# Two identities folded into a weight product, and half of the input loaded on a second DMA queue

## The chip, the cores and the metric

The kernel runs on one core of one Trainium2 chip. The metric is the time of one launch on the device in microseconds (us). Three runs of the kernel before gave 75.98, 76.18 and 76.68 us; the median is 76.18 us. Smaller is better.

## The reference

There are 1024 tokens (32 x 32) of 512 features. Two layers with a residual each are applied, one a mixture of low-rank experts, the other a low-rank term picked per token:

```
# layer 0: top 2 of 8 experts, rank 16 each
logits = x @ Wr.T + 5 * one_hot(language id)
gates  = softmax over the top 2 of logits, 0 elsewhere
y = x + x @ W0.T + 2 * sum_e gates[e] * (x @ A[e].T) @ B[e].T
# layer 1: one of 5 labelers (3 occur), rank 32 each
z = y + y @ W1.T + 0.5 * (y @ lora_A[labeler]) @ lora_B_w.T
```

## The kernel before, in words

Both layers are linear but for the gates, so the kernel multiplies weights with weights first. With L = [W0 | B] (512 x 640, called l) and R = W1.T (512 x 512, called r), both cut into K = 4 slices of 128 rows of the summed dimension, it builds three products:

- M = (I + W0)T (I + W1)T, of four blocks of 128 x 512 in PSUM banks 0 to 3, and C = B (I + W1)T in bank 4. They come from one loop over the four slices k: `bank[j] += l[k, block j] * r[k]` for j in 0 to 4. The kernel before adds one identity to the diagonal block of r (`add_eye`, L302) and the other afterwards: `m_out` (L361) adds r itself to the finished bank.
- N = (I + W0)T A1 for the narrow labelers' weights, five blocks of 160 columns (`labelers_weights`, L501), in banks 5, 6, 7, 5, 6. `n_out` (L347) adds a1_raw for the identity.

Then come eight narrow products of 128 tokens each with [A | Wr | N] (`narrow`, 296 columns), which give the experts' inner products, the logits and the labelers' inner products. Then come the wide products `x * M` in nine blocks (`wide`), each with the experts' and the labelers' terms, an eviction by ScalarE or VectorE, and a store.

Every operand of a matmul is split into two float32r parts, a high one (ScalarE, `hi`, L213) and a low one, raw minus high (VectorE, `lo`, L300), and each product is three matmuls: hi*hi, hi*lo, lo*hi. So each slice has to land, get its identity from VectorE, pass through ScalarE and through VectorE again before TensorE can use all of it.

Everything is issued by hand. Each engine runs the list that is written for it, in that order, and semaphores join the lists. All loads are on the queue of SyncE (SP) in program order: slice 0 in two pieces (L181, L182), slices 1 and 2 (L184), a1_raw (L186), slice 3 (L184), then the first half of the tokens of x in four pieces (L189), the narrow weights aw_raw (L191), the ids, and the second half of x. PE is TensorE, PEld its weight loads, DVE VectorE, ACT ScalarE.

TensorE starts with ten matmuls on zeros (WARMUPS, SHORT_WARMUPS), which depend on no load. `labelers_weights(3)` writes the bank that `labelers_weights(0)` used, so it waits until `n_full[0]` has been read out of it (L503).

Of the kernel before, what the change touches and what calls it, by code (L numbers as in the profile page):

```python
# [8 lines left out]
ALU = mybir.AluOpType  # L9
# [9 lines left out]
def build(nc, x, ids, lr, aw, a1t, b1, out):  # L19
# [6 lines left out]

    K, T = x.shape[1], x.shape[2]
# [16 lines left out]
    WARMUPS, SHORT_WARMUPS = 7, 3  # L44
    assert D == 512 and N == 512 and ER == P and E == 8 and NB == K + 1

    with ExitStack() as ctx:
# [3 lines left out]
        def sem(name):  # L51
            return ctx.enter_context(nc.semaphore(name))
# [55 lines left out]
        FIRST, SPLIT = 2 * P, LW - 2 * P  # L108

        def r_raw(k, a=0, b=D):  # L110
            base = SPLIT if k == 0 else LW
            return lr_raw[:, k, base + a:base + b]
# [6 lines left out]
        def n_bank(j):  # L119
            return bank[5 + j % 3]  # L120
# [13 lines left out]
        l0_lo_ok, r0_hi_ok, r0_lo_ok = sem("l0_lo_ok"), sem("r0_hi_ok"), sem("r0_lo_ok")  # L134
# [8 lines left out]
        m_done, m_full_ok, m_hi_ok, m_lo_ok = sem("m_done"), sem("m_full_ok"), sem("m_hi_ok"), sem("m_lo_ok")  # L143
# [34 lines left out]
        @block.sync  # L178
        def _(sp):

            sp.dma_start(lr_raw[:, 0, SPLIT + HALF:LW + D], lr[:, 0, SPLIT + HALF:LW + D]).then_inc(first_in, 16)  # L181
            sp.dma_start(lr_raw[:, 0, 0:SPLIT + HALF], lr[:, 0, 0:SPLIT + HALF]).then_inc(rest_in, 16)  # L182
            for k in range(1, K):
                sp.dma_start(lr_raw[:, k, :], lr[:, k, :]).then_inc(lr_in[k], 16)  # L184
                if k == 2:
                    sp.dma_start(a1_raw[:, :, :], a1t).then_inc(a1_in, 16)  # L186
            for c in range(CH):
                for k in range(K):
                    sp.dma_start(xy[:, k, toks(c)], x[:, k, toks(c)]).then_inc(x_in[c][k], 16)  # L189
                if c == 0:  # L190
                    sp.dma_start(aw_raw[:, :, :], aw).then_inc(aw_in, 16)  # L191
                    sp.dma_start(ids_sb[:, :, :], ids).then_inc(ids_in, 16)
            sp.dma_start(b1_raw[:, :], b1).then_inc(b1_in, 16)

            for n, (c, o, s, b) in enumerate(BLOCKS):
                sp.wait_ge(out_ok[n], 1)
                sp.dma_start(out[:, o, s], xy[:, o, s]).then_inc(stored, 16)
            sp.wait_ge(stored, 16 * len(BLOCKS))
# [12 lines left out]
        def _(act):  # L211
            def hi(out_, in_, ok):
                act.activation(out_, in_, ACT.Copy).then_inc(ok, 1)  # L213

            act.wait_ge(top_exp_set, 1)
# [3 lines left out]
            hi(r_hi[:, 0, HALF:D], r_raw(0, HALF, D), r0_hi_ok)  # L219
            act.wait_ge(rest_in, 16)  # L220
            hi(l_hi[:, 0, FIRST:LW], l0_rest, l0_rest_hi_ok)
            act.wait_ge(eye_ok, 1)
            hi(r_hi[:, 0, 0:HALF], r_raw(0, 0, HALF), r0_hi_ok)
            for k in range(1, K):
                act.wait_ge(eye_ok, k + 1)
                hi(r_hi[:, k, :], r_raw(k), r_hi_ok)
                act.wait_ge(lr_in[k], 16)
                hi(l_hi[:, k, :], l_raw(k), l_hi_ok)
                if k == 2:
                    act.wait_ge(a1_in, 16)  # L230
                    hi(a1_split[:, :, 0, :], a1_raw[:, :, :], a1_hi_ok)

            for c in range(CH):
                for k in range(K):
                    act.wait_ge(x_in[c][k], 16)
                    hi(x_hi[:, k, toks(c)], xy[:, k, toks(c)], x_hi_ok)
                if c == 0:
                    act.wait_ge(aw_in, 16)
                    hi(nw_hi[:, :, 0:AW], aw_raw[:, :, :], aw_hi_ok)

            for j in range(K):
                act.wait_ge(n_full_ok, j + 1)
                hi(nw_hi[:, j, AW:NW], n_full[:, j, :], n_hi_ok)
            act.wait_ge(n_full_ok, NB)
            hi(d_split[:, 0, :], n_full[:, K, :], n_hi_ok)

            def m_half(j):
                act.wait_ge(m_full_ok, j + 1)
                hi(m_hi[:, j, :], r_raw(j), m_hi_ok)
# [22 lines left out]
            m_half(0)  # L272
            m_half(1)
# [24 lines left out]
        def _(dve):  # L298
            def lo(out_, full, hi_, ok):
                dve.tensor_tensor(out_, full, hi_.bitcast(F32), ALU.subtract).then_inc(ok, 1)  # L300

            def add_eye(k):  # L302
                dve.wait_ge(lr_in[k] if k > 0 else rest_in, 16)
                diagonal = r_raw(k, k * P, (k + 1) * P)
                dve.tensor_tensor(diagonal, diagonal, ident[:, :], ALU.add).then_inc(eye_ok, 1)
# [11 lines left out]
            lo(l_lo[:, 0, FIRST:LW], l0_rest, l_hi[:, 0, FIRST:LW], l0_lo_ok)  # L317
            dve.wait_ge(r0_hi_ok, 2)
# [13 lines left out]
            def x_half(c, ks):  # L332
                for k in ks:
# [7 lines left out]
            dve.wait_ge(iota_set, 1)  # L341
            dve.wait_ge(ids_in, 16)
            dve.tensor_tensor(lang_hot[:, :, :], iota_e[:, :].unsqueeze(1).to_broadcast([P, TILES, E]),
                              ids_sb[:, 0, :].unsqueeze(2).to_broadcast([P, TILES, E]), ALU.is_equal).then_inc(hot_set, 1)
            dve.tensor_tensor(lab_hot[:, :, :], iota_e[:, 0:L].unsqueeze(1).to_broadcast([P, TILES, L]),
                              ids_sb[:, 1, :].unsqueeze(2).to_broadcast([P, TILES, L]), ALU.is_equal).then_inc(hot_set, 1)
            dve.wait_ge(hot_set, 2)  # L347
            dve.tensor_scalar(lang_bias[:, :, :], lang_hot[:, :, :], LANG_BIAS, None, ALU.mult).then_inc(masks_ready, 1)
            dve.tensor_scalar(lab_mask[:, :, :], lab_hot[:, :, :], LABELER_SCALING, None, ALU.mult).then_inc(masks_ready, 1)

            def n_out(j):
                dve.wait_ge(n_done, j + 1)
                if j < K:
                    dve.tensor_tensor(n_part[:, j, :], n_bank(j)[:, 0:LR], a1_raw[:, j, :], ALU.add).then_inc(n_part_ok, 1)
                else:
                    dve.tensor_copy(n_part[:, j, :], n_bank(j)[:, 0:LR]).then_inc(n_part_ok, 1)
                dve.wait_ge(n_part_ok, j + 1)
                dve.tensor_tensor(n_full[:, j, :], n_bank(j)[:, LR:2 * LR], n_part[:, j, :], ALU.add).then_inc(n_full_ok, 1)
# [37 lines left out]
            m_half(3)  # L396
            dve.wait_ge(masks_ready, 2)
# [94 lines left out]
        def _(pe):  # L492
# [85 lines left out]
            first, rest = range(2), range(2, NB)  # L578
            low_half0, high_half0 = slice(0, HALF), slice(HALF, D)
            pe.wait_ge(l0_first_hi_ok, 1)  # L580
            pe.wait_ge(r0_hi_ok, 1)
            for j in first:
                mm(bank[j][:, high_half0], l_hi[:, 0, blk(j)], r_hi[:, 0, high_half0], start=True)
# [20 lines left out]
            for j in range(NB):  # L604
                mm(bank[j][:, low_half0], l_hi[:, 0, blk(j)], r_lo[:, 0, low_half0])
# [115 lines left out]
```

## Time and profile before

| | |
|---|---|
| median of 3 runs | 76.18 us |
| the profiled execution's own time | 76.69 us |
| its span, first to last instruction | 74.5 us |
| TensorE busy | 70.1 us (94%) |
| VectorE busy | 45.8 us (61%) |
| ScalarE busy | 26.0 us (35%) |
| read from HBM, written | 5.27 MB, 2.10 MB |

The profile shows one execution. Its own time is 2.19 us more than its span and 0.51 us more than the median of the three runs. PE busy is not PE at its peak, since matmuls are pipelined; what counts is where PE starts, how far apart its matmuls start, and where it sits idle.

### The profile page before, as it was taken

How to read it: one execution, taken by the hardware profiler on the slowest of the kernel's cores; microseconds unless marked ns; L12 is line 12 of the kernel's file. 1: busy time of each engine (PE TensorE's matmuls, PEld its weight loads, DVE VectorE, ACT ScalarE, POOL GpSimd, SP SyncE). 2: the span in 40 equal slices, each digit the busy share in tenths (PEclk: the TensorE clock that was granted, in tenths of full speed). 3: DMA queues.
4: the chain of work that ended last, by engine and by line, in shares of the span. 5: the costliest groups of instructions: out<-in, count | busy, mean ns of one | idle time of the engine just before them, and what ended most of it. 6: DMA issues, size and time to landing. Idle time of an engine off the chain costs nothing.

```text
span 74.5 us, 1049 instructions
## 1 busy us (share of the span) xinstructions
PE 70.1 (94%) x394; PEld 61.1 (82%) x394; DVE 45.8 (61%) x123; ACT 26.0 (35%) x51; POOL 0.8 (1%) x8
## 2 busy tenths in 40 slices
PE   4999899999799999999999999999999999999960
PEld 1389688889698899999998988878888888888950
DVE  0091589999998998339705999973439970213200
ACT  6260698996242846223233300005041000305020
POOL 4000000000000000000000000000000000000000
PEclk9999999999999999999999999999999999999999
DMA  0998999981000000000000000000006900000842
GB/s 11 308 326 323 382 357 398 400 273 57 0 0 0 0 0 0 0 0 4 0 9 0 0 0 0 0 0 0 0 0 242 330 0 0 0 0 0 323 169 70
DMA packets 3716, 7.42 MB, mean 100 GB/s; under 512 B 544, under 2 KB 800, under 8 KB 3712
## 3 DMA queue, kind: packets, MB, share of 16 engines
q1 hardware_dynamic: 3712, 7.37, 27.7%
q8 instruction: 3, 0.05, 0.3%
q14 instruction: 1, 0.01, 0.0%
HBM read 5.27 MB, written 2.10 MB: 99 GB/s over the span
## 4 chain that ended last, share of the span: by engine, by line
PE 70%; DMA 11%; ACT 7%; DVE 5%; SPq 3%; issue 1%
PE ps L494 68%; DMA lr_raw<-in_lr 11%; ACT x_hi L213 4%; DVE x_lo L300 3%; PE ps L547 1%; PE ps L534 1%; SPq L184 1%; DVE nw_lo L300 1%; ACT r_hi L213 1%; ACT l_hi L213 1%; ACT nw_hi L213 1%; SPq L186 1%; SPq L182 1%; ACT xy L270 1%; SPq L181 1%
## 5 line engine op out<-in xcount | busy, mean ns | idle before, releaser
L494 PE MATMUL ps<-x_hi,m_hi 128*128 128x512 f32 (+1 forms) x36 | 13.5, 375 | 0.0
L494 PE MATMUL ps<-x_hi,m_lo 128*128 128x512 f32 (+1 forms) x36 | 13.2, 367 | 0.0
L494 PE MATMUL ps<-x_lo,m_hi 128*128 128x512 f32 (+1 forms) x36 | 13.2, 366 | 0.0
L494 PE MATMUL ps<-nw_hi,x_hi 128*128 128x296 f32 x32 | 9.6, 301 | 0.0
L494 PE MATMUL ps<-nw_lo,x_hi 128*128 128x296 f32 x32 | 9.6, 299 | 0.0
L494 PE MATMUL ps<-nw_hi,x_lo 128*128 128x296 f32 x32 | 9.5, 298 | 0.0
L494 PEld LDWEIGHTS ps<-x_hi,m_lo 128*128 128x128 f32 x36 | 6.8, 188 | 1.2
L494 PEld LDWEIGHTS ps<-x_lo,m_hi 128*128 128x128 f32 x36 | 6.8, 189 | 1.0
L494 PEld LDWEIGHTS ps<-x_hi,m_hi 128*128 128x128 f32 x36 | 6.8, 188 | 1.0
L494 PE MATMUL ps<-r_hi,l_hi 128*128 128x512 f32 (+1 forms) x25 | 7.0, 381 | 0.4 <-ACT l_hi L213 0.4
L213 ACT ACTIVATE lowT<-ps 96x512 fp32r<-96x512 f32 x2 | 1.2, 594 | 16.8 <-PE ps L547 16.8
L494 PE MATMUL ps<-r_lo,l_hi 128*128 128x512 f32 (+1 forms) x25 | 6.4, 356 | 0.0
L470 DVE COPY xy<-ps 128x512 f32<-128x512 f32 (+1 forms) x4 | 2.4, 622 | 6.3 <-PE ps L494 6.3
L494 PE MATMUL ps<-r_hi,l_lo 128*128 128x512 f32 (+1 forms) x22 | 6.3, 383 | 0.0
L494 PEld LDWEIGHTS ps<-nw_lo,x_hi 128*128 128x128 f32 x32 | 6.0, 189 | 0.0
L494 PEld LDWEIGHTS ps<-nw_hi,x_hi 128*128 128x128 f32 x32 | 6.0, 188 | 0.0
L494 PEld LDWEIGHTS ps<-nw_hi,x_lo 128*128 128x128 f32 x32 | 6.0, 189 | 0.0
L253 ACT ACTIVATE hb<-ps 128x296 f32<-128x296 f32 x8 | 3.3, 418 | 7.4 <-PE ps L494 7.4
L270 ACT ACTIVATE xy<-ps 128x512 f32<-128x512 f32 (+1 forms) x5 | 2.6, 553 | 9.3 <-PE ps L494 9.3
L494 PEld LDWEIGHTS ps<-r_hi,l_hi 128*128 128x128 f32 x25 | 4.7, 217 | 1.0 <-issue 0.5
L494 PEld LDWEIGHTS ps<-r_lo,l_hi 128*128 128x128 f32 x25 | 4.6, 201 | 0.6
L300 DVE TENSOR_TENSOR x_lo<-xy,x_hi 128x512 fp32r<-128x512 f32 x8 | 5.1, 686 | 0.0
(85 smaller groups left out, 115.2 us busy)
## 6 DMA issues: line engine op xcount, KB each, us to landing
xy<-in_x SPq DMA_DIRECT2D x8, 256.0 KB, 7.6
out<-xy SPq DMA_DIRECT2D x7, 256.0 KB, 2.4
lr_raw<-in_lr SPq DMA_DIRECT2D x3, 576.0 KB, 7.0
lr_raw<-in_lr SPq DMA_DIRECT2D x1, 320.0 KB, 3.1
a_raw<-in_a1t SPq DMA_DIRECT2D x1, 320.0 KB, 7.3
aw_raw<-in_aw SPq DMA_DIRECT2D x1, 272.0 KB, 7.7
lr_raw<-in_lr SPq DMA_DIRECT2D x1, 256.0 KB, 2.8
out<-xy SPq DMA_DIRECT2D x2, 128.0 KB, 1.7
```

The lines of the kernel that those rows point to most:

```text
L181: sp.dma_start(lr_raw[:, 0, SPLIT + HALF:LW + D], lr[:, 0, SPLIT + HALF:LW + D]).then_inc(first_in, 16)
L182: sp.dma_start(lr_raw[:, 0, 0:SPLIT + HALF], lr[:, 0, 0:SPLIT + HALF]).then_inc(rest_in, 16)
L184: sp.dma_start(lr_raw[:, k, :], lr[:, k, :]).then_inc(lr_in[k], 16)
L186: sp.dma_start(a1_raw[:, :, :], a1t).then_inc(a1_in, 16)
L213: act.activation(out_, in_, ACT.Copy).then_inc(ok, 1)
L253: act.activation(hb[:, t, :], h_bank(t)[:, 0:NW], ACT.Copy).then_inc(hb_ok, 1)
L270: act.activation(xy[:, o, s], acc(n), ACT.Copy).then_inc(out_ok[n], 1)
L300: dve.tensor_tensor(out_, full, hi_.bitcast(F32), ALU.subtract).then_inc(ok, 1)
L470: dve.tensor_copy(xy[:, o, s], acc(n)).then_inc(out_ok[n], 1)
L494: return nc.tensor.matmul(to, stationary, moving, start=start, stop=stop)
L534: last = nc.tensor.transpose(bank[4 + c][:, blk(i)], hb[:, t, 0:ER], ident[:, :])
L547: last = nc.tensor.transpose(bank[4][0:3 * R1, blk(i)], low_x3[:, t, :, :].rearrange("p h r -> p (h r)"), ident[:, :])
```

## The change

It makes these edits:

- `add_eye` adds the identity to the diagonal block of both l and r, in one VectorE instruction over two blocks of 128 columns. `m_out` is gone: the high and low parts of M are taken straight from the bank. `n_out` becomes a plain copy on ScalarE, and VectorE keeps the second addition.
- The four pieces of the first half of x and the narrow weights are issued by ScalarE on its own queue, ahead of its table load. SP issues the ids and then the second half of x behind slice 3.
- Of slice 0, the piece that comes first holds blocks 3 and 4 of l where it held 0 and 1. ScalarE takes their high parts in two instructions, and VectorE the high part of the right half of r.
- The comparisons that make the masks move on VectorE from before N to after M.
- The high parts of the second half of x are taken on ScalarE after N, around the first of M.
- Two of the three short warm-up matmuls go.

```diff
-    WARMUPS, SHORT_WARMUPS = 7, 3
+    WARMUPS, SHORT_WARMUPS = 7, 1
...
-        FIRST, SPLIT = 2 * P, LW - 2 * P
+        FIRST = range(NB - 2, NB)
+        SPLIT = LW - 2 * P
...
         def _(sp):
...
-            for c in range(CH):
-                for k in range(K):
-                    sp.dma_start(xy[:, k, toks(c)], x[:, k, toks(c)]).then_inc(x_in[c][k], 16)
-                if c == 0:
-                    sp.dma_start(aw_raw[:, :, :], aw).then_inc(aw_in, 16)
-                    sp.dma_start(ids_sb[:, :, :], ids).then_inc(ids_in, 16)
+            sp.dma_start(ids_sb[:, :, :], ids).then_inc(ids_in, 16)
+            for k in range(K):
+                sp.dma_start(xy[:, k, toks(1)], x[:, k, toks(1)]).then_inc(x_in[1][k], 16)
...
+            for k in range(K):
+                act.dma_start(xy[:, k, toks(0)], x[:, k, toks(0)]).then_inc(x_in[0][k], 16)
+            act.dma_start(aw_raw[:, :, :], aw).then_inc(aw_in, 16)
             act.wait_ge(top_exp_set, 1)
             act.activation(warm[:, :], top_exp[:, 0, 0:1], ACT.Exp).then_inc(warmed, 1)
 
             act.wait_ge(first_in, 16)
-            hi(r_hi[:, 0, HALF:D], r_raw(0, HALF, D), r0_hi_ok)
+            for j in FIRST:
+                hi(l_hi[:, 0, blk(j)], l0_first[:, (j - FIRST[0]) * P:(j - FIRST[0] + 1) * P], l0_first_hi_ok)
             act.wait_ge(rest_in, 16)
-            hi(l_hi[:, 0, FIRST:LW], l0_rest, l0_rest_hi_ok)
             act.wait_ge(eye_ok, 1)
-            hi(r_hi[:, 0, 0:HALF], r_raw(0, 0, HALF), r0_hi_ok)
+            hi(l_hi[:, 0, 0:SPLIT], l0_rest, l0_rest_hi_ok)
+            hi(r_hi[:, 0, 0:HALF], r_raw(0, 0, HALF), r0_low_hi_ok)
...
+            def n_out(j):
+                act.wait_ge(n_done, j + 1)
+                act.activation(n_part[:, j, :], n_bank(j)[:, 0:LR], ACT.Copy).then_inc(n_part_ok, 1)
...
             def m_half(j):
-                act.wait_ge(m_full_ok, j + 1)
-                hi(m_hi[:, j, :], r_raw(j), m_hi_ok)
+                act.wait_ge(m_done, j + 1)
+                hi(m_hi[:, j, :], bank[j], m_hi_ok)
...
             def add_eye(k):
                 dve.wait_ge(lr_in[k] if k > 0 else rest_in, 16)
-                diagonal = r_raw(k, k * P, (k + 1) * P)
-                dve.tensor_tensor(diagonal, diagonal, ident[:, :], ALU.add).then_inc(eye_ok, 1)
+                blocks = lr_raw[:, k, :].rearrange("p (b c) -> p b c", c=P)
+                both = blocks[:, 0:4:3, :] if k == 0 else blocks[:, k:k + NB + 1:NB, :]
+                dve.tensor_tensor(both, both, ident[:, :].unsqueeze(1).to_broadcast([P, 2, P]), ALU.add).then_inc(eye_ok, 1)
...
-            def m_out(j):
-                dve.wait_ge(m_done, j + 1)
-                dve.tensor_tensor(r_raw(j), bank[j], r_raw(j), ALU.add).then_inc(m_full_ok, 1)
-
             def m_half(j):
                 dve.wait_ge(m_hi_ok, j + 1)
-                lo(m_lo[:, j, :], r_raw(j), m_hi[:, j, :], m_lo_ok)
-
-            x_half(1, range(0, 2))
+                lo(m_lo[:, j, :], bank[j], m_hi[:, j, :], m_lo_ok)
+
             n_out(0)
```

SP's queue, as its instructions stand in the program before (xy is the input x, lr_raw holds l and r, a_raw is a1_raw):

```order
L181 DMA lr_raw<-in_lr 128x512
L182 DMA lr_raw<-in_lr 128x640
L184 DMA lr_raw<-in_lr 128x1152 x2
L186 DMA a_raw<-in_a1t 128x640
L184 DMA lr_raw<-in_lr 128x1152
L189 DMA xy<-in_x 128x512 x4
L191 DMA aw_raw<-in_aw 128x544
L192 DMA ids_sb<-in_ids 128x16
L189 DMA xy<-in_x 128x512 x4
```

Of these, the first group of four from in_x and the one from in_aw are no longer on this queue; in_ids now stands right behind the last lr_raw, ahead of the second group from in_x.

ScalarE at the start of the program, after:

```order
L216 DMA xy<-in_x 128x512 x4
L217 DMA aw_raw<-in_aw 128x544
L219 ACT_TABLE_LOAD
L219 ACTIVATE warm<-top_exp 128x1
L212 ACTIVATE l_hi<-lr_raw 128x128 x2
L212 ACTIVATE l_hi<-lr_raw 128x384
L212 ACTIVATE r_hi<-lr_raw 128x256
L212 ACTIVATE r_hi<-lr_raw 128x512
```

Five loads have left SP's queue and stand ahead of everything else that ScalarE does.

VectorE between the first half of x and the second block of N, before (n_part and n_full are the two steps of N's sum out of PSUM):

```order
L300 TENSOR_TENSOR x_lo<-xy,x_hi 128x512 x4
L300 TENSOR_TENSOR nw_lo<-aw_raw,nw_hi 128x4x136
L343 TENSOR_TENSOR lang_hot<-iota_e,ids_sb 128x64
L345 TENSOR_TENSOR lab_hot<-iota_e,ids_sb 128x40
L348 TENSOR_SCALAR lang_bias<-lang_hot 128x64
L349 TENSOR_SCALAR lab_mask<-lab_hot 128x40
L300 TENSOR_TENSOR x_lo<-xy,x_hi 128x512 x2
L354 TENSOR_TENSOR n_part<-ps,a_raw 128x160
L358 TENSOR_TENSOR n_full<-ps,n_part 128x160
```

Here the first n_part is last, behind the masks and two pieces of x_lo.

The same place on VectorE, after:

```order
L313 TENSOR_TENSOR x_lo<-xy,x_hi 128x512 x4
L313 TENSOR_TENSOR nw_lo<-aw_raw,nw_hi 128x4x136
L357 TENSOR_TENSOR n_full<-ps,n_part 128x160 x2
L313 TENSOR_TENSOR nw_lo<-n_full,nw_hi 128x160
L357 TENSOR_TENSOR n_full<-ps,n_part 128x160
L313 TENSOR_TENSOR nw_lo<-n_full,nw_hi 128x160
```

Seven instructions have left the stretch between nw_lo and the first n_full: four of the masks, two of x_lo, and n_part, which ScalarE now does.

## Rows read from the trace of the kernel before

**Rows 1.** The page: busy time of each engine.

```profile
PE 70.1 (94%) x394; PEld 61.1 (82%) x394; DVE 45.8 (61%) x123; ACT 26.0 (35%) x51; POOL 0.8 (1%) x8
```

**Rows 2.** Chain that ended last, from slice 3 on: start us, us, what.

```profile
3.06 8.23 DMA lr_raw<-in_lr
...
19.87 18.91 PE ps L494 x127
```

**Rows 3.** Waits of PE: engine, line, waited for: us in total, times, longest.

```profile
PE ps L494 <- DVE n_full L358: 0.5, 1, 0.5
PE ps L494 <- ACT l_hi L213: 0.4, 1, 0.4
```

**Rows 4.** Timeline of SP's issues: start us, us, queue, line, transfer.

```profile
0.74 0.38 SPq L181 DMA_DIRECT2D lr_raw<-in_lr  x1
1.17 0.42 SPq L182 DMA_DIRECT2D lr_raw<-in_lr  x1
1.64 0.90 SPq L184 DMA_DIRECT2D lr_raw<-in_lr  x2
3.53 3.46 SPq L189 DMA_DIRECT2D xy<-in_x  x4
```

**Rows 5.** Page, DMA issues: KB each, median us from issue to landing.

```profile
xy<-in_x SPq DMA_DIRECT2D x8, 256.0 KB, 7.6
...
lr_raw<-in_lr SPq DMA_DIRECT2D x3, 576.0 KB, 7.0
...
aw_raw<-in_aw SPq DMA_DIRECT2D x1, 272.0 KB, 7.7
```

**Rows 6.** Stretches: bounds us, length, busy by engine, clock, DMA share, GB/s.

```profile
4.16:9.20 5.04, 4.73 (x30) 4.39 (x28) 2.73 (x8) 2.20 (x4) 0.00 (x0) 1.00 0.98 348
12.50:15.90 3.40, 3.40 (x16) 2.81 (x15) 3.40 (x6) 3.40 (x7) 0.00 (x0) 1.00 1.06 392
```

**Rows 7.** Timeline, slice 1 from its landing to TensorE: start us, us, engine.

```profile
7.53 0.29 DVE L305 TENSOR_TENSOR lr_raw<-lr_raw,ident 128x128 f32<-128x128 f32 x1 [1.60 <-DMA lr_raw<-in_lr]
9.26 1.38 PE L494 MATMUL ps<-r_hi,l_hi 128*128 128x512 f32 x5 [0.37 <-ACT l_hi L213]
```

**Rows 8.** Timeline, TensorE's later slices, and N where it stalls.

```profile
12.75 1.29 PE L494 MATMUL ps<-r_hi,l_hi 128*128 128x512 f32 x5
17.14 0.78 PE L494 MATMUL ps<-a_split,l_hi 128*128 128x320 f32 x4
18.16 0.78 PE L494 MATMUL ps<-a_split,l_hi 128*128 128x320 f32 x4
19.87 0.85 PE L494 MATMUL ps<-a_split,l_hi 128*128 128x320 f32 x4 [0.52 <-DVE n_full L358]
```

**Rows 9.** Timeline, VectorE from slice 3 to the first n_part.

```profile
11.31 0.29 DVE L305 TENSOR_TENSOR lr_raw<-lr_raw,ident 128x128 f32<-128x128 f32 x1 [0.49 <-DMA lr_raw<-in_lr]
14.33 2.49 DVE L300 TENSOR_TENSOR x_lo<-xy,x_hi 128x512 fp32r<-128x512 f32 x4
16.73 0.72 DVE L300 TENSOR_TENSOR nw_lo<-aw_raw,nw_hi 128x544 fp32r<-128x544 f32 x1
19.14 0.32 DVE L354 TENSOR_TENSOR n_part<-ps,a_raw 128x160 f32<-128x160 f32 x1
```

**Rows 10.** Timeline, the start: table load, zeros, and the first matmuls on data.

```profile
0.73 1.28 ACT L216 ACT_TABLE_LOAD   x1 [0.73 <-PEq L714]
0.99 3.49 PE L494 MATMUL ps<-zeros 128*128 128x512 bf16 x10 [0.99 <-DVE zeros L307]
4.23 0.78 PE L494 MATMUL ps<-r_hi,l_hi 128*128 128x256 f32 x2
6.60 0.76 PE L494 MATMUL ps<-r_hi,l_hi 128*128 128x256 f32 x5
```

**Rows 11.** Groups by shape: line engine op, shapes, count, busy us, mean ns.

```profile
L300 DVE TENSOR_TENSOR l_lo<-lr_raw,l_hi 128x256 fp32r<-128x256 f32 x1 | 0.4, 419 | 0.0
L369 DVE TENSOR_TENSOR lr_raw<-ps,lr_raw 128x512 f32<-128x512 f32 x4 | 2.6, 684 | 0.0
```

More of the change, by code:

```diff
@@ L133, in build @@
         l0_first_hi_ok, l0_rest_hi_ok = sem("l0_first_hi_ok"), sem("l0_rest_hi_ok")
-        l0_lo_ok, r0_hi_ok, r0_lo_ok = sem("l0_lo_ok"), sem("r0_hi_ok"), sem("r0_lo_ok")
+        r0_high_hi_ok, r0_low_hi_ok = sem("r0_high_hi_ok"), sem("r0_low_hi_ok")
+        l0_lo_ok, r0_lo_ok = sem("l0_lo_ok"), sem("r0_lo_ok")
         l_hi_ok, l_lo_ok, r_hi_ok, r_lo_ok = sem("l_hi_ok"), sem("l_lo_ok"), sem("r_hi_ok"), sem("r_lo_ok")
@@ L142, in build @@
                                                           sem("n_hi_ok"), sem("n_lo_ok"))
-        m_done, m_full_ok, m_hi_ok, m_lo_ok = sem("m_done"), sem("m_full_ok"), sem("m_hi_ok"), sem("m_lo_ok")
+        m_done, m_hi_ok, m_lo_ok = sem("m_done"), sem("m_hi_ok"), sem("m_lo_ok")
         c_hi_ok, c_lo_ok = sem("c_hi_ok"), sem("c_lo_ok")
@@ L226, in _ @@
                 hi(r_hi[:, k, :], r_raw(k), r_hi_ok)
-                act.wait_ge(lr_in[k], 16)
                 hi(l_hi[:, k, :], l_raw(k), l_hi_ok)
@@ L231, in _, with x_half, n_half @@
                     hi(a1_split[:, :, 0, :], a1_raw[:, :, :], a1_hi_ok)
-            for c in range(CH):
-                for k in range(K):
+            def x_half(c, ks):
+                for k in ks:
                     act.wait_ge(x_in[c][k], 16)
                     hi(x_hi[:, k, toks(c)], xy[:, k, toks(c)], x_hi_ok)
[L237 to L241, printed above, removed]
+            def n_out(j):
+                act.wait_ge(n_done, j + 1)
+                act.activation(n_part[:, j, :], n_bank(j)[:, 0:LR], ACT.Copy).then_inc(n_part_ok, 1)
+            def n_half(j):
                 act.wait_ge(n_full_ok, j + 1)
-                hi(nw_hi[:, j, AW:NW], n_full[:, j, :], n_hi_ok)
-            act.wait_ge(n_full_ok, NB)
-            hi(d_split[:, 0, :], n_full[:, K, :], n_hi_ok)
+                hi(nw_hi[:, j, AW:NW] if j < K else d_split[:, 0, :], n_full[:, j, :], n_hi_ok)
+            x_half(0, range(K))
+            act.wait_ge(aw_in, 16)
+            hi(nw_hi[:, :, 0:AW], aw_raw[:, :, :], aw_hi_ok)
+            n_out(0)
+            for j in range(1, NB):
+                n_out(j)
+                n_half(j - 1)
+            n_half(K)
+            x_half(1, range(0, 2))
             def m_half(j):
-                act.wait_ge(m_full_ok, j + 1)
-                hi(m_hi[:, j, :], r_raw(j), m_hi_ok)
+                act.wait_ge(m_done, j + 1)
+                hi(m_hi[:, j, :], bank[j], m_hi_ok)
             def h_out(t):
@@ L272, in _ @@
             m_half(0)
+            x_half(1, range(2, K))
             m_half(1)
@@ L303, in add_eye @@
                 dve.wait_ge(lr_in[k] if k > 0 else rest_in, 16)
-                diagonal = r_raw(k, k * P, (k + 1) * P)
-                dve.tensor_tensor(diagonal, diagonal, ident[:, :], ALU.add).then_inc(eye_ok, 1)
+                blocks = lr_raw[:, k, :].rearrange("p (b c) -> p b c", c=P)
+                both = blocks[:, 0:4:3, :] if k == 0 else blocks[:, k:k + NB + 1:NB, :]
+                dve.tensor_tensor(both, both, ident[:, :].unsqueeze(1).to_broadcast([P, 2, P]), ALU.add).then_inc(eye_ok, 1)
             dve.memset(zeros[:, :], 0.0).then_inc(zeros_set, 1)
             dve.wait_ge(first_in, 16)
-            dve.tensor_copy(l_hi[:, 0, 0:FIRST], l0_first).then_inc(l0_first_hi_ok, 1)
-            dve.wait_ge(r0_hi_ok, 1)
+            dve.tensor_copy(r_hi[:, 0, HALF:D], r_raw(0, HALF, D)).then_inc(r0_high_hi_ok, 1)
+            dve.wait_ge(r0_high_hi_ok, 1)
             lo(r_lo[:, 0, HALF:D], r_raw(0, HALF, D), r_hi[:, 0, HALF:D], r0_lo_ok)
-            dve.wait_ge(l0_first_hi_ok, 1)
-            lo(l_lo[:, 0, 0:FIRST], l0_first, l_hi[:, 0, 0:FIRST], l0_lo_ok)
+            dve.wait_ge(l0_first_hi_ok, 2)
+            lo(l_lo[:, 0, SPLIT:LW], l0_first, l_hi[:, 0, SPLIT:LW], l0_lo_ok)
             dve.wait_ge(ident_set, 2)
@@ L316, in _ @@
             dve.wait_ge(l0_rest_hi_ok, 1)
-            lo(l_lo[:, 0, FIRST:LW], l0_rest, l_hi[:, 0, FIRST:LW], l0_lo_ok)
-            dve.wait_ge(r0_hi_ok, 2)
+            lo(l_lo[:, 0, 0:SPLIT], l0_rest, l_hi[:, 0, 0:SPLIT], l0_lo_ok)
+            dve.wait_ge(r0_low_hi_ok, 1)
             lo(r_lo[:, 0, 0:HALF], r_raw(0, 0, HALF), r_hi[:, 0, 0:HALF], r0_lo_ok)
@@ L339, in _ @@
             lo(nw_lo[:, :, 0:AW], aw_raw[:, :, :], nw_hi[:, :, 0:AW], aw_lo_ok)
[L341 to L349, printed above, removed]
-            def n_out(j):
[L352 to L356, printed above, removed]
+            def n_out(j):
                 dve.wait_ge(n_part_ok, j + 1)
@@ L385, in _ @@
             n_half(4)
-            m_out(0)
-            m_out(1)
+            x_half(1, range(0, 2))
+            m_half(0)
             x_half(1, range(2, K))
-            m_out(2)
-            m_out(3)
-            m_half(0)
             m_half(1)
@@ L396, in _ @@
             m_half(3)
+            dve.wait_ge(iota_set, 1)
+            dve.wait_ge(ids_in, 16)
+            dve.tensor_tensor(lang_hot[:, :, :], iota_e[:, :].unsqueeze(1).to_broadcast([P, TILES, E]),
+                              ids_sb[:, 0, :].unsqueeze(2).to_broadcast([P, TILES, E]), ALU.is_equal).then_inc(hot_set, 1)
+            dve.tensor_tensor(lab_hot[:, :, :], iota_e[:, 0:L].unsqueeze(1).to_broadcast([P, TILES, L]),
+                              ids_sb[:, 1, :].unsqueeze(2).to_broadcast([P, TILES, L]), ALU.is_equal).then_inc(hot_set, 1)
+            dve.wait_ge(hot_set, 2)
+            dve.tensor_scalar(lang_bias[:, :, :], lang_hot[:, :, :], LANG_BIAS, None, ALU.mult).then_inc(masks_ready, 1)
+            dve.tensor_scalar(lab_mask[:, :, :], lab_hot[:, :, :], LABELER_SCALING, None, ALU.mult).then_inc(masks_ready, 1)
             dve.wait_ge(masks_ready, 2)
@@ L575, in _ @@
                 mm(bank[7][:, 0:P], z, z, start=True, stop=True)
[L578 to L583, printed above, removed]
+            rest = range(FIRST[0])
+            low, high = slice(0, HALF), slice(HALF, D)
+            pe.wait_ge(r0_high_hi_ok, 1)
+            for j in FIRST:
+                pe.wait_ge(l0_first_hi_ok, j - FIRST[0] + 1)
+                mm(bank[j][:, high], l_hi[:, 0, blk(j)], r_hi[:, 0, high], start=True)
             pe.wait_ge(r0_lo_ok, 1)
-            for j in first:
-                mm(bank[j][:, high_half0], l_hi[:, 0, blk(j)], r_lo[:, 0, high_half0])
+            for j in FIRST:
+                mm(bank[j][:, high], l_hi[:, 0, blk(j)], r_lo[:, 0, high])
             pe.wait_ge(l0_lo_ok, 1)
-            for j in first:
-                mm(bank[j][:, high_half0], l_lo[:, 0, blk(j)], r_hi[:, 0, high_half0])
+            for j in FIRST:
+                mm(bank[j][:, high], l_lo[:, 0, blk(j)], r_hi[:, 0, high])
             pe.wait_ge(l0_rest_hi_ok, 1)
             for j in rest:
-                mm(bank[j][:, high_half0], l_hi[:, 0, blk(j)], r_hi[:, 0, high_half0], start=True)
+                mm(bank[j][:, high], l_hi[:, 0, blk(j)], r_hi[:, 0, high], start=True)
             for j in rest:
-                mm(bank[j][:, high_half0], l_hi[:, 0, blk(j)], r_lo[:, 0, high_half0])
-            pe.wait_ge(r0_hi_ok, 2)
+                mm(bank[j][:, high], l_hi[:, 0, blk(j)], r_lo[:, 0, high])
+            pe.wait_ge(r0_low_hi_ok, 1)
             for j in range(NB):
-                mm(bank[j][:, low_half0], l_hi[:, 0, blk(j)], r_hi[:, 0, low_half0])
-            for j in first:
-                mm(bank[j][:, low_half0], l_lo[:, 0, blk(j)], r_hi[:, 0, low_half0])
+                mm(bank[j][:, low], l_hi[:, 0, blk(j)], r_hi[:, 0, low])
+            for j in FIRST:
+                mm(bank[j][:, low], l_lo[:, 0, blk(j)], r_hi[:, 0, low])
             pe.wait_ge(l0_lo_ok, 2)
@@ L604, in _ @@
             for j in range(NB):
-                mm(bank[j][:, low_half0], l_hi[:, 0, blk(j)], r_lo[:, 0, low_half0])
+                mm(bank[j][:, low], l_hi[:, 0, blk(j)], r_lo[:, 0, low])
             for k in range(1, K - 1):
@@ L702 @@
     lr = np.concatenate([left, w1t], 2)
-    lr[:, 0] = np.concatenate([left[:, 0, 2 * P:], w1t[:, 0], left[:, 0, :2 * P]], 1)
+    lr[:, 0] = np.concatenate([left[:, 0, :-2 * P], w1t[:, 0], left[:, 0, -2 * P:]], 1)
     b1 = np.asarray(inputs["L1_cond_lora_B_w"]).T
```

## The prediction

> **What bounds the kernel now.** I read the page first: TensorE is busy 94% of the span, and VectorE and ScalarE 61 and 35% [rows 1]. Then the chain that ended last: it comes from the load of slice 3, and from 19.87 us on it is TensorE without a break, 18.91 us in its first piece alone [rows 2]. The waits of PE give all it loses on the way: 0.4 us before slice 1, for the high part of l, and 0.5 us in N, for n_full [rows 3]. So the time is the moment at which TensorE has the weights, plus its own stream. That stream is the same in both programs but for two short matmuls on zeros. From slice 1 on the stream has one hole: the rounds of N start 1.02 us apart (17.14 to 18.16), and the fourth starts 1.71 us after the third [rows 8], so the hole is worth **0.7 us**. The start of slice 1 is set by a load: it lands at 7.53, gets its identity then, and reaches TensorE at 9.26 [rows 7], 1.73 us later.
>
> The next question is what sets the landings. In 4.16 to 9.20 the DMA engines are 98% busy at 348 GB/s, in 12.50 to 15.90, where x in pieces of 256 KB comes, 1.06 at 392 GB/s [rows 6]. They have nothing left to give. x isn't wanted before slice 3 is split, and it is no part of a wait of TensorE [rows 3].
>
> **The change part by part.** All sums are made on the profiled execution, 76.69 us with its span of 74.5; the median of the runs, 76.18, is 0.51 lower, and I carry a difference over as it is.
>
> *The second queue.* SP issues one transfer each 0.43 to 0.47 us: 0.74, 1.17, 1.64, up to 3.53 for the seventh [rows 4]. ScalarE is free to issue from 0.73, where its table load starts now [rows 10]. At that pace three pieces of x are out when SP issues slice 1 at 1.64. If both queues share the same busy engines transfer for transfer, 3 x 262 kB = 786 kB [rows 5] move before slice 1 is complete that moved after it before, which at 392 GB/s [rows 6] is 2.0 us. No row shows two queues at once, so this is an estimate, and its ends are these: 0, if ScalarE's transfers only take time that the others leave, and all five transfers ahead, 4 x 262 + 279 = 1327 kB [rows 5] at 348 GB/s [rows 6], 3.8 us. I take 2.0 because issue times set the order in which transfers enter busy engines, and both queues issue from the same moment. Slice 3 has all 1327 kB ahead of it: at 392 GB/s 3.4 us, so it lands at 14.7 where it landed at 11.29 [rows 2].
>
> The rows show engines that are already full under one queue. The Trainium skill ("DMA: Bandwidth & Descriptors", section "Issuing engines are not separate DMA queues") says the same as a rule against this change: whichever engine issues, transfers run on the same 16 DMA engines and interleave, and a second issuer saves only its time to issue. By that rule the sum stays; if each queue brought bandwidth of its own, it would be the first rival below.
>
> *The identities.* add_eye now covers 256 columns: an operation of 128x256 on VectorE takes 0.42 us [rows 11] where add_eye takes 0.29 [rows 7], so 0.13 more, and for slice 1 it is on the path. Between them: **+2.1 us** at the start of slice 1, 11.4 instead of 9.26. Slice 2 follows with no hole now (12.75 is where slice 1 ends) [rows 8]; it is issued at 2.11 and takes 7.0 us [rows 4, 5], with four pieces ahead 2.7 more, so it lands at 11.8 and is ready 1.86 later at 13.7, while TensorE comes to it at 12.75 + 2.1 = 14.9. So TensorE is 2.1 us late when it comes to N.
>
> *Is slice 3 then in time?* From its add_eye to the end of nw_lo VectorE works without a pause from 11.31 to 17.45 [rows 9], 6.14 us. Its low part of l was done when x_lo began, at 14.33, 3.0 us after the landing. With the landing at 14.7 and 0.13 for the wider add it is done at 17.9. N wants it at 2.1 after the present time; the round before 17.14 began about 1.0 earlier, at 16.1, so at 18.2 [rows 8]. It fits, with 0.3 us to spare, and from there on slice 3 would be the bound in place of slice 1.
>
> *The hole in N.* VectorE reaches n_part at 19.14 now, having done the four mask instructions and two of x_lo behind nw_lo, in 1.7 us [rows 9]. These and n_part leave it. After: nw_lo ends at 14.7 + 0.13 + 6.14 = 21.0, the first n_full 0.3 later at 21.3. TensorE wants the fourth round at 19.87 - 0.7 + 2.1 = 21.3. So the hole closes, **-0.7 us**, at the last moment; each further 0.1 us in slice 3's landing opens it again by as much.
>
> *What is hidden.* m_out (4 x 0.68 us on VectorE [rows 11]) goes. It stood beside the narrow products, on no wait of TensorE [rows 3], and so gives nothing. On ScalarE come five copies of n_part and five issues. ScalarE is 35% busy [rows 1]; a copy of it takes the place of VectorE's, and x_hi moves into its idle time behind N. If ScalarE were late here, its evictions of the narrow products would hold up the fourth of these, four products before it matters; I count 0. That n_out is now passed from ScalarE to VectorE adds one handover per round, outside TensorE's stream as long as the bank is read before the round after next.
>
> *The start.* Five issues at 0.47 us hold ScalarE to about 3.1, the table load of 1.28 us [rows 10] and the warm-up instruction to about 4.6. Its first high part, now of l, is ready at 4.9, so the first matmul on data comes at 4.9 instead of 4.23 [rows 10]. The second piece of slice 0 has two pieces of x ahead, 1.3 us, and TensorE goes on with it at about 6.7. 18 half and 3 full matmuls are left, as much as 12 full ones; a full one is 0.23 us apart from the next (N without its hole, and the rows of slice 1 to slice 2: 15 in 12.75 - 9.26 [rows 7, 8]). That makes 2.8 us, to 9.5: well before 11.4. This delay is hidden by the wait for slice 1.
>
> Sum: +2.1 - 0.7 = **+1.4 us**: 78.1 for an execution like the profiled one, and 76.18 + 1.4 = **77.6 us** for the median.
>
> **The rivals.**
>
> *The weights are not delayed.* x comes beside them at no cost, because SP's packets go first or because two queues move more than one. Against it: the engines are full [rows 6]. For it: SP's issues from 3.53 on take 3.46 us for four [rows 4], so this one queue was at times pushed back, and the 348 GB/s while slices of 576 KB move are less than the 392 of x. Then slice 1 starts 0.13 late and the hole closes: -0.6, **75.6 us**. With the higher rate also for the 1180 kB up to slice 1, 0.4 us more is won: 75.2.
>
> *A smaller share for ScalarE's queue.* One piece ahead of slice 1 instead of three is 0.7 us: +0.7 + 0.13 - 0.7 = +0.1, and two pieces +0.8: **76.3 to 77.0 us**.
>
> *TensorE's clock.* On the first data two matmuls of 256 columns take 0.78 us, and at 6.60 five take 0.76 [rows 10]: these paces are those of its two levels, 1.2 and 2.4 GHz (the granted clock reads 1.00 in both [rows 6]), and before the rise it had worked without a pause from 0.99, zeros first. After, it pauses from 4.1 to 4.9, from about 6.2 to 6.7 and from 9.5 to 11.4. If it stays at 1.2 GHz through slice 0, the rest of that takes 12 x 0.45 = 5.4 us (ten zeros of 3968 columns in 3.49 us [rows 10] make 0.45 for 512) and ends at 12.1, 0.7 after slice 1 could start: **78.3 us**. If it is low through half of slice 1 as well, 7.5 x 0.22 = 1.6 more. For it: new pauses. Against it: a pause of 0.4 us before slice 1 and one of 0.5 us in N [rows 3] left the pace as it was.
>
> *The hole stays.* Slice 3 lands later than 14.7, or ScalarE hands n_part over late: the same sum without the gain, **78.3 us**.
>
> **How the numbers follow.** Forecast (about three pieces ahead, 77.0 to 78.1): 0.42. Clock, hole, or more than three pieces ahead (78.1 to 79.5): 0.18. Smaller share (76.0 to 77.0): 0.15. No delay (75.4 to 76.0): 0.16. No delay and more bandwidth (below 75.4): 0.09. One per cent, about what a measurement of this kernel tells from no change, is 0.76 us. Faster by more is the last case and a little of the one before, 0.1; within 1%, 75.42 to 76.94, is the rest of no delay and most of the smaller share, 0.28; slower 0.62. Since cases of both signs hold much of it, the range is **75.6 to 79.0**: it leaves out the lower third of no delay, what lies under it, and the top of the slow case, together 0.18. The forecast's own range is 77.0 to 78.1.
>
> **What the profile after would show.** The landing of slice 1, seen in the idle time of add_eye: about 9.5 and not 7.5. TensorE's wait before slice 1: nearly 2 us and not 0.4. The first wide matmul of slice 1 at 11.4. No wait on n_full in N. add_eye at 0.42 us. No wait of TensorE after N, as now. The forecast is wrong if slice 1 lands before 8.5, if TensorE's matmuls of slice 0 or 1 are twice as long, or if a wait appears behind the narrow products that ScalarE's or VectorE's new order has made.

## The result, and the profile after

| | before | after |
|---|---|---|
| median of 20 runs | 76.68 us | 77.84 us |
| ratio to before, 95% interval | 1 | **1.0112** (1.0072 to 1.0152) |
| the profiled execution, its span | 76.69, 74.5 us | 77.61, 75.8 us |

The change makes the kernel slower by 1.1%, 0.9 us; in a second set of runs the ratio was 1.0165 (1.0098 to 1.0232). The ratio compares only executions within 1.5% of the fastest of their kernel (10 of the 20 after, with spans of 74.8 to 75.9 us), and so lies under the 1.015 of the two medians. The spans of the two profiles differ by 1.3 us.

The chain that ended last, after, in order of time (start us, us, what):

```profile
1.18 4.80 DMA lr_raw<-in_lr
...
7.18 32.90 PE ps L494 x202
```

It answers to [rows 2]. The chain of before left the loads with slice 3 and came to TensorE in N. This one leaves them with the **second piece of slice 0**, which lands at 5.98, passes VectorE (the identity) and ScalarE (the high part), and is on TensorE from 7.18 on. From there TensorE waits for nothing. The waits of PE say so too: two waits for l_hi, both in slice 0, and none on n_full, against [rows 3]:

```profile
PE ps L494 <- ACT l_hi L212: 1.3, 2, 1.0
```

The timeline of after, the rows that answer to [rows 7, 8, 10] (first data, the second piece, the landing of slice 1 in the add for it, slice 0, slice 1, the third and fourth rounds of N):

```profile
5.22 0.77 PE L494 MATMUL ps<-r_hi,l_hi 128*128 128x256 f32 x2 [0.95 <-ACT l_hi L212]
7.18 1.01 PE L494 MATMUL ps<-r_hi,l_hi 128*128 128x256 f32 x3 [0.34 <-ACT l_hi L212]
8.40 0.43 DVE L319 TENSOR_TENSOR lr_raw<-lr_raw,ident 128x256 f32<-128x256 f32 x1 [0.35 <-DMA lr_raw<-in_lr]
8.63 1.27 PE L494 MATMUL ps<-r_hi,l_hi 128*128 128x256 f32 x5
10.77 0.76 PE L494 MATMUL ps<-r_lo,l_hi 128*128 128x256 f32 x5
11.37 1.32 PE L494 MATMUL ps<-r_hi,l_hi 128*128 128x512 f32 x5
20.21 0.78 PE L494 MATMUL ps<-a_split,l_hi 128*128 128x320 f32 x4
21.24 0.78 PE L494 MATMUL ps<-a_split,l_hi 128*128 128x320 f32 x4
```

Slice 1 starts at 11.37 where it started at 9.26. Its load landed at 8.40, and with the 1.73 us of [rows 7] and the wider add it was ready at about 10.3. What kept it until 11.37 was slice 0. Five matmuls of 256 columns take 1.27 us at 8.63 and 0.76 at 10.77: TensorE was at its lower level, 1.2 GHz, until some 9.7 us, where before it was at the upper one, 2.4 GHz, by 6.6 [rows 10]. The fourth round of N starts 1.03 us after the third, so the hole of 0.7 us is closed. Start +2.1, hole -0.7: 1.4 us, beside the 1.3 us of the spans.

The stretch from 4.0 to 7.5 us, before and then after (columns as in [rows 6]):

```profile
4.00:7.50 3.50, 3.50 (x24) 3.50 (x23) 1.86 (x5) 0.97 (x3) 0.00 (x0) 1.00 0.96 326
```

```profile
4.00:7.50 3.50, 2.20 (x9) 1.68 (x8) 1.82 (x5) 2.09 (x6) 0.00 (x0) 1.00 1.06 413
```

In this stretch the DMA engines moved 413 GB/s where they had moved 326, at a busy share of 1.06 and 0.96. Ahead of it, from 2.5 to 4.0 us, it was the other way: 298 GB/s after, 360 before. Up to 7.5 us the sums are 1.98 MB after and 1.81 MB before; in two other profiles with one queue (`before_again`, `e7` below) they are 2.03 and 1.97. So up to there the second queue brought no more bytes in all.

Which queue moved what, up to the landing of slice 1, before (to 7.53 us) and then after (to 8.40; queue, packets, MB, share of the engines; q1 is SP's; q10 is ScalarE's, with 1.33 MB in all, its five loads):

```profile
q1 hardware_dynamic: 614, 1.84, 74.2%
```

```profile
q1 hardware_dynamic: 488, 1.44, 52.4%
q10 hardware_dynamic: 455, 0.84, 27.6%
```

The weights up to slice 1 are 1.18 MB. So before, 0.66 MB of what SP issues behind slice 1 had moved by the time slice 1 was complete; after, 0.26 MB of it had, and 0.84 MB of x and the narrow weights.

### The profile page after: what moved, and what is told of

Its sections match the earlier page's. It is cut to its first block, busy times and chain, and to the rows that moved or that the text cites. A ratio compares the mean times of both kernels' runs of the same rounds, so it can differ in the third digit from the quotient of the medians.

```text
span 75.8 us, 1043 instructions
## 1 busy us (share of the span) xinstructions
PE 71.0 (94%) x392; PEld 61.7 (81%) x392; DVE 43.0 (57%) x114; ACT 26.2 (35%) x57; POOL 0.8 (1%) x8
## 2 busy tenths in 40 slices
DMA packets 3718, 7.43 MB, mean 98 GB/s; under 512 B 545, under 2 KB 801, under 8 KB 3713
## 3 DMA queue, kind: packets, MB, share of 16 engines
q10 hardware_dynamic: 720, 1.33, 4.7%
## 4 chain that ended last, share of the span: by engine, by line
PE 87%; DMA 6%; ACT 1%; DVE 1%; SPq 1%; issue 0%; DVEq 0%; ACTq 0%
PE ps L494 85%; DMA lr_raw<-in_lr 6%; PE ps L534 1%; PE ps L547 1%; ACT l_hi L212 1%; DVE lr_raw L319 1%; ACT xy L282 1%; SPq L183 1%; DVEq L316 0%; ACTq L225 0%
## 5 line engine op out<-in xcount | busy, mean ns | idle before, releaser
L494 PE MATMUL ps<-x_hi,m_hi 128*128 128x512 f32 (+1 forms) x36 | 13.5, 375 | 0.0
L494 PE MATMUL ps<-r_hi,l_hi 128*128 128x512 f32 (+1 forms) x25 | 7.7, 415 | 1.3 <-ACT l_hi L212 1.3
L494 PEld LDWEIGHTS ps<-r_hi,l_hi 128*128 128x128 f32 x25 | 5.2, 242 | 2.6 <-DVE r_hi L323 1.5
```

What stands on the lines that cost most here:

```text
L494: return nc.tensor.matmul(to, stationary, moving, start=start, stop=stop)
```

## The experiments

Ratios are to the kernel before, run beside it on the same chip. Spans and timelines are those of one profile each.

**1. All loads back on SP** (`e1`). The changed kernel without

```diff
-            for k in range(K):
-                act.dma_start(xy[:, k, toks(0)], x[:, k, toks(0)]).then_inc(x_in[0][k], 16)
-            act.dma_start(aw_raw[:, :, :], aw).then_inc(aw_in, 16)
```

and with these five in their old places on SP.

> The changed kernel with the first half of x and the narrow weights back on SP's queue, in the order of the kernel before; all else as changed. Theory (the second queue makes the start late, first by its landings and by ScalarE's busy start, then by TensorE's slow clock in slice 0, and the rest of the change closes the hole in N): slice 1 lands at 7.5, its first matmul starts at 9.3 to 9.5, no wait on n_full, span 73.9 to 74.1, 0.5 to 0.6 us under the kernel before. Rival (the wider add_eye, the new split of slice 0 or ScalarE's longer list cost on their own): span at 74.5 or over.

Ratio **0.9873** (0.9814 to 0.9932), span 73.4. Its timeline:

```profile
4.33 0.49 PE L494 MATMUL ps<-r_hi,l_hi 128*128 128x256 f32 x2 [0.26 <-ACT l_hi L215]
8.91 1.32 PE L494 MATMUL ps<-r_hi,l_hi 128*128 128x512 f32 x5
```

There is no wait on n_full, and slice 1 starts at 8.91. The gain is larger than expected, 1.1 us of span and not 0.6; in this run slice 1 landed by 6.83, 0.7 earlier than in the profile of before, at the same issue. So with the rest of the change in place, the second queue turns a faster kernel into a slower one.

**2. The queue alone** (`e3`), on the kernel before: the same loads moved, nothing else.

```diff
+            for k in range(K):
+                act.dma_start(xy[:, k, toks(0)], x[:, k, toks(0)]).then_inc(x_in[0][k], 16)
+            act.dma_start(aw_raw[:, :, :], aw).then_inc(aw_in, 16)
             act.wait_ge(top_exp_set, 1)
```

> The kernel before with one part of the change alone: the first half of x and the narrow weights on ScalarE's queue, ahead of its table load. Theory: slice 1 lands at about 8.4, slice 0 is late and slow, slice 1 starts at 11.2 to 11.4, the hole in N of 0.7 us is still there (VectorE's list is the old one) or smaller, span 76.0 to 76.6. Rival (it is not the queue): slice 1 starts near 9.3 and the span is at 74.5.

Ratio **1.0322** (1.0276 to 1.0367), span 76.9. The queue costs more alone than in the change, and more than expected. The landing is as expected (8.47), the start of slice 1 too (11.20), but the hole has grown: the third round starts at 20.03 and the fourth 2.17 us later. The old order is why: VectorE works without a pause from slice 3 (13.64, 2.3 us later than before) to n_full, while TensorE comes to the third round only 1.9 us later.

```profile
22.20 0.85 PE L494 MATMUL ps<-a_split,l_hi 128*128 128x320 f32 x4 [0.98 <-DVE n_full L358]
```

**3. More zeros** (`e2`): the changed kernel, with the pause ahead of the first data filled.

```diff
-    WARMUPS, SHORT_WARMUPS = 7, 1
+    WARMUPS, SHORT_WARMUPS = 9, 3
```

> The changed kernel with nine long and three short matmuls on zeros in place of seven and one, so that they end at about 5.15 where the first data comes at 5.2. Theory (the clock sets the start of slice 1 now, not its landing at 8.4): TensorE gets fast at about 6 to 7 us as in the kernel before, slice 0 ends near 10.1, slice 1 starts at 10.1 to 10.3 in place of 11.37, span 74.6 to 74.8. Rival (the landings alone make the 2 us): slice 1 still starts at 11.3 and the span stays at 75.8.

Ratio **1.0045** (1.0010 to 1.0079), span 74.9. The rival, landings alone, is out: with slice 1 landing at 8.44, as in the change, it starts at 10.31. The ratio rests on spans of 74.8 to 75.2, that of the change on 74.8 to 75.9, so some executions of the change are as short as those of e2. The gain over the change is 0.5 us by the two ratios (whose intervals touch) and 0.9 us between the two profiles.

```profile
7.30 0.62 PE L494 MATMUL ps<-r_hi,l_hi 128*128 128x256 f32 x3 [0.77 <-ACT l_hi L212]
10.31 1.39 PE L494 MATMUL ps<-r_hi,l_hi 128*128 128x512 f32 x5
```

**4. The change, once more** (`after_again`).

> The changed kernel itself, once more. If TensorE's late rise to 2.4 GHz (near 9.7 us in the first profile) belongs to the change, it comes late again and slice 1 starts at 11.3 to 11.5, span 75.6 to 76.0. If the moment of the rise varies from run to run, another profile can show it at 6 to 8 us, slice 1 then starts at 10.2 to 10.5 and the span is 74.8 to 75.0. Slice 1 lands at 8.3 to 8.5 in either case.

Span 76.2, ratio 1.0165 (1.0098 to 1.0232). TensorE was slow in slice 0 again, in another way: its first matmuls on data ran at the upper level (0.49 us for two, at a granted clock of 1.00), and after the pauses, 1.22 us ahead of them and 0.72 behind, it went back. The stretch behind them (the granted clock, 0.55, stands ahead of the DMA share and the GB/s):

```profile
7.20:10.60 3.40, 3.34 (x15) 3.24 (x16) 2.15 (x5) 1.57 (x4) 0.00 (x0) 0.55 1.03 390
```

Slice 1 starts at 11.72, with its landing at 8.33; both this start and the span are over what was expected. Three of the six executions read a mean granted clock of 0.973 to 0.977 and have spans of 76.2 and 76.3; the other three read 1.000 and have 75.3 to 76.0. Two profiles of the change show a slow slice 0, as does e3 with its pause of 1.00 us; e2 does not. The length of a pause alone does not decide: e4 and e10 below keep the upper level through pauses of 1.19 and 1.28 us behind the first piece.

**5. Fewer zeros, all loads on SP** (`e8`), a test of the clock without the queue.

```diff
-    WARMUPS, SHORT_WARMUPS = 7, 1
+    WARMUPS, SHORT_WARMUPS = 3, 1
```

> The kernel with all loads on SP (e1), but three long matmuls on zeros where it has seven, so that TensorE pauses from about 2.4 to 4.3 us. The loads are untouched. Theory (the pause ahead of the first data is what delays the clock, and a late clock alone costs about a microsecond): the rise comes after 7 us, slice 1 starts at 10.0 to 10.8 in place of 8.9, the time is 1.0 to 1.7 us over e1. Rival (the clock rises at its own time, whatever TensorE did ahead): the rise as in e1, the time within 0.3 us of e1.

Ratio 0.9953 (0.9909 to 0.9997), span 74.4, 1.0 over e1. A matmul group of slice 0 that takes 0.76 us in e1, and in the other two profiles with all loads on SP and the same eight zeros (e7 and the second of e1), takes 1.27 here, and slice 1 starts at 9.96, though its load had landed at 7.43, early enough for 9.3:

```profile
7.17 1.27 PE L494 MATMUL ps<-r_hi,l_hi 128*128 128x256 f32 x5
9.96 1.32 PE L494 MATMUL ps<-r_hi,l_hi 128*128 128x512 f32 x5
```

So fewer zeros, and with them a pause of 1.52 us ahead of the data, cost 0.8 to 1.5% over the two ratios of e1, 0.6 to 1.1 us, without any second queue. The moment of the rise varies by itself too: the first two matmuls on data take 0.49 us in e1 and 0.77 in its second profile, where TensorE comes to the upper level only between 6.5 and 7.0 us.

**6. Issue behind the table load** (`e4`): the changed kernel, the five issues lower.

```diff
             act.activation(warm[:, :], top_exp[:, 0, 0:1], ACT.Exp).then_inc(warmed, 1)
+            for k in range(K):
+                act.dma_start(xy[:, k, toks(0)], x[:, k, toks(0)]).then_inc(x_in[0][k], 16)
+            act.dma_start(aw_raw[:, :, :], aw).then_inc(aw_in, 16)
```

> The changed kernel with ScalarE's five issues behind its table load and warm-up instruction in place of ahead of them, so at 2.2 to 4.6. Theory (share of the queue by what is issued ahead): the first piece lands at 3.6 to 4.0 and the second near 4.5, as before; ScalarE's first high part still comes at 4.7; slice 1 lands at 7.6 to 8.2; the clock rises late if the pause of TensorE after the zeros is what delays it. Span 75.2 to 75.8. Rival (the whole delay is x's bytes ahead of slice 1): slice 1 starts by as much earlier as it lands, span 74.4 or less.

Ratio 1.0100 (1.0047 to 1.0154), span 75.0. By the ratio it is no faster than the change. ScalarE issues while its table load runs (from 1.19), so the loads are barely later, but ScalarE is free at 3.80 and not at 4.76. In this profile the clock is up early, and what is left is the landings, both later than expected: the second piece at 5.5, slice 1 at 8.30, each with its own wait.

```profile
6.64 0.62 PE L494 MATMUL ps<-r_hi,l_hi 128*128 128x256 f32 x3 [1.19 <-ACT l_hi L212]
10.16 1.40 PE L494 MATMUL ps<-r_hi,l_hi 128*128 128x512 f32 x5 [0.41 <-ACT l_hi L212]
```

**7. The old order around N** (`e7`), on e1: masks and two pieces of x back ahead of N; both identities and n_part on ScalarE stay. On ScalarE the same two pieces go back ahead of N. On VectorE:

```diff
             lo(nw_lo[:, :, 0:AW], aw_raw[:, :, :], nw_hi[:, :, 0:AW], aw_lo_ok)
+            dve.wait_ge(iota_set, 1)
...
+            x_half(1, range(0, 2))
...
             n_half(4)
-            x_half(1, range(0, 2))
```

> The kernel with all loads on SP (e1), with the mask instructions and two pieces of the second half of x back between nw_lo and N on VectorE, and those two pieces ahead of N on ScalarE. Both identities and n_part on ScalarE stay. Theory (the order on VectorE closed the hole in N, the place of n_part only a little of it): N's fourth round waits on n_full for 0.2 to 0.5 us, span 73.6 to 74.0, 0.2 to 0.5 over e1. Rival (the removal of n_part from VectorE alone closes it): no wait, span as e1, 73.4.

Ratio 1.0001 (0.9946 to 1.0055), span 74.0. The hole is back, 1.57 us between the rounds. So n_part on ScalarE does not close it by itself; the new order is needed. Whether the order would do it with n_part still on VectorE was not run.

```profile
17.81 0.78 PE L495 MATMUL ps<-a_split,l_hi 128*128 128x320 f32 x4
19.38 0.85 PE L495 MATMUL ps<-a_split,l_hi 128*128 128x320 f32 x4 [0.37 <-DVE n_full L368]
```

With the old order the kernel equals the one before: the identities, the eviction straight from PSUM and n_part on ScalarE bring nothing that shows.

**8. The kernel before, once more** (`before_again`).

> The kernel before, once more, for the spread of one profile: the landing of slice 1 was 7.53 there and 6.8 with the same loads in e1. If landings vary by this much from run to run, it lands between 6.8 and 7.6 and slice 1 starts at 8.9 to 9.3; the wait on n_full stays at 0.5 to 1.0 us; span 73.9 to 74.6.

Span 74.0, slice 1 in at 7.17, 387 GB/s in 4.0 to 7.5. The wait on n_full was 0.35, with 1.54 us between the rounds. So 0.5 us between two profiles is within the spread.

**9. e1 again, and two variants of it.** `e1` once more:

> The kernel with all loads on SP (e1), once more, beside fresh runs of the kernel before: the first time the ratio was 0.987. If it is a better kernel and not a good draw, its ratio is 0.980 to 0.995 again, span 73.4 to 74.1.

Ratio **0.9805** (0.9743 to 0.9868): it is the better kernel. It rests on spans of 73.1 to 73.6. The profile, with a span of 74.7, is not one of these: slice 1 lands at 8.25 in it, and at 8.6 in that of e9 (span 75.0), both with one queue. So single profiles can show a late landing without the second queue too. Then `e9`, which takes blocks 1 and 2 ahead of the identity:

```diff
-            act.wait_ge(eye_ok, 1)
-            hi(l_hi[:, 0, 0:SPLIT], l0_rest, l0_rest_hi_ok)
+            hi(l_hi[:, 0, P:SPLIT], lr_raw[:, 0, P:SPLIT], l0_rest_hi_ok)
+            act.wait_ge(eye_ok, 1)
+            hi(l_hi[:, 0, 0:P], lr_raw[:, 0, 0:P], l0_rest_hi_ok)
```

> e1 with three short matmuls on zeros again, and with the high parts of blocks 1 and 2 of slice 0, which get no identity, taken on ScalarE ahead of the wait for the identity, block 0 behind it; TensorE takes the blocks in that order. Theory (in e1 TensorE sat idle 0.3 us before the first data and 0.5 us before the second piece, so its own stream bounds all from there on): these pauses shrink, slice 1 starts at 8.5 to 8.7 in place of 8.9, 0.2 to 0.4 us under e1. Rival (slice 1's landing and split bound its start at 8.6 to 9.3): no gain over e1.

Ratio 0.9814 (0.9762 to 0.9866): no gain over e1. Last `e10`, with only the second piece of slice 0 on ScalarE's queue:

```diff
-            sp.dma_start(lr_raw[:, 0, 0:SPLIT + HALF], lr[:, 0, 0:SPLIT + HALF]).then_inc(rest_in, 16)
...
+            act.dma_start(lr_raw[:, 0, 0:SPLIT + HALF], lr[:, 0, 0:SPLIT + HALF]).then_inc(rest_in, 16)
```

> e1 with the second piece of slice 0 alone on ScalarE's queue, behind its warm-up instruction; x stays on SP's. So two queues are at work in the first microseconds, with no bytes ahead of the weights that were behind them. Theory (two queues move more: 393 to 414 GB/s in 4.0 to 7.5 us where x came on the second queue, 326 to 387 with one): slice 1 lands at 6.2 to 6.8, the second piece at 4.5 to 5.2; the time within 0.3 us of e1, since TensorE doesn't wait for slice 1 there. Rival (the rate is that of the 2 KB pieces of x, not of the number of queues): the GB/s of 2.5 to 4.0 us stay at 365 or less and slice 1 lands no earlier than 6.8.

Ratio 0.9947 (0.9900 to 0.9994), so 1.4% over e1, which neither theory had. The second piece, issued at 1.20 and not 1.17, now shares the engines with slice 1. It lands at 5.7, where in e1 it had landed by 4.9, and TensorE waits for it:

```profile
6.91 0.62 PE L494 MATMUL ps<-r_hi,l_hi 128*128 128x256 f32 x3 [1.28 <-ACT l_hi L214]
```

On the rate it is undecided: 337 GB/s in 2.5 to 4.0, which speaks for the rival, slice 1 in at 6.2 and 413 GB/s in 4.0 to 7.5, which speaks against it, most of that with one queue only. Up to 7.5 us it moved 2.06 MB, beside 2.03 in `before_again` with one queue.

## Why the prediction came out, point by point

The forecast was +1.4 us (77.6); measured were +0.9 and +1.3 us by the ratios, +1.3 in the spans. The direction and the size hold, the size by luck in part: two steps in between failed, and their errors made up for each other. Slice 1 landed 1.1 us earlier than forecast, and slice 0 ended 1.9 us later.

- *"2.0 us" for the bytes ahead of slice 1.* It landed 0.9 later, at 8.40. The bytes were about as said: ScalarE's queue had moved 0.84 MB by then, where the forecast has 786 kB. What fails is "that moved after it before" as the whole account. Even with one queue, 0.66 MB issued behind slice 1 had moved by its landing; with two it was 0.26. What was added is 0.84 less 0.40 MB: 1.1 us at the 392 GB/s of the forecast, near the 0.9 measured. The term for slice 3, 3.4 us by the same rule, was too large as well: it landed 2.2 us later, at 13.5. In the five profiles with x on the second queue slice 1 landed between 8.30 and 8.47; with all loads on SP, at 6.5 to 7.5 in five profiles, and at 8.25 and 8.6 in two others. Against those five the queue's price at this landing is about 1.3 us.
- *"This delay is hidden by the wait for slice 1."* It was not, and this is the step that matters. TensorE's resumption with the second piece (7.18, forecast 6.7) was half a microsecond late, and the work that was put at 2.8 us took 4.2 with most of it at the lower level (3.0 in e2, at the upper one), so slice 0 ended at 11.4 and slice 1 did not wait at all. The forecast of 11.4 for slice 1 was met by another sum. The clock stood among the rivals with its pauses and its mechanism; I had it come on top of the landing, where it took its place.
- *The first data at 4.9* came at 5.22: ScalarE's fifth issue took 0.64 us and the table load started at 3.30.
- *"-0.7 us" in N* held, with room where I had none (slice 3 landed at 13.5, not 14.7). e7 shows that the hole is back with the old order on VectorE and ScalarE.
- *Slice 3 in time, m_out off the path, n_part on ScalarE at no cost, no new wait behind N*: held; after 7.18 TensorE waits for nothing.
- *The rule of the Trainium skill* ("DMA: Bandwidth & Descriptors", section "Issuing engines are not separate DMA queues"): the two queues' landings stand side by side (slice 0 at 5.98, x at 4.9 and 6.3), so they interleaved, as it says. By it a second issuer saves only issue time. The 413 GB/s beside 326 look like more, but one queue alone reached 387 in another profile, and up to 7.5 us it moved 2.03 MB there against 1.98 after, so no run here shows bandwidth that belongs to the second queue.

The parts, then, between profiles: the order around N about -0.6 to -0.7 us (e7 against e1 in span: 74.0 and 73.4; 1.0 to 1.5 by the ratios, which come from separate sets of runs); the queue +1.5 us by landings (e2 against e1: 74.9 and 73.4; 1.3 by the ratios); the slow clock in slice 0 +0.9 (the change against e2: 75.8 and 74.9; 0.5 by the ratios). What stays open is why the clock was down early in the one profile and late in the other, why e4 and e10 kept it up, and why the rate of one queue in 4.0 to 7.5 us varies between 326 and 387 GB/s.

## What to carry to other kernels

Loads that nobody waits for yet belong behind those that somebody does, on whichever queue; on a second queue they take their share of the same DMA engines beside the urgent ones. When a start slips, look at what the slip does to TensorE's clock before calling it hidden: here it cost another 0.5 to 0.9 us. And split a change of several parts before judging it, since one that is 1.1% slower held a part that is 1.3 to 2.0% faster.

## What the runs showed of the hardware

- TensorE's lower level can return in the middle of a start: granted clock 0.55 in 7.2 to 10.6 us, after pauses of 1.22 and 0.72 us around 1 us of work. It does not always: in e4 and e10 matmuls of 256 columns ran at the upper level (0.62 us for three) right behind pauses of 1.19 and 1.28 us.
- At a busy share between 0.96 and 1.06, the DMA engines moved from 326 to 413 GB/s.
- One queue's transfers overlap: with all loads on SP, 0.66 MB of later ones had moved when slice 1 was complete. A second queue takes its share beside them: 0.84 MB of x against 1.44 MB of SP's up to the landing of slice 1.
- ScalarE's queue issues DMAs while its table load runs (issues from 1.19 us, the load until 2.02), if the load stands first; behind the issues the load waits for all five, to 3.30.
- Two profiles of one kernel, before, differ by 0.5 us in span.
